# Cross keys stacked by transfers through memory, with two banks to an instruction and new orders, in a decoder layer

**Profiler page.** One profiled execution on the slowest core, in us unless ns is written; L12 is line 12 of the kernel. 1 busy time (PEld: TensorE's weight loads), 2 busy tenths in 40 slices (PEclk: granted clock), 3 DMA queues, 4 the chain that ended last, 5 costly groups with the idle time before them and its releaser, 6 DMA issues.

```text
span 117.2 us, 3454 instructions; the slowest of 8 cores (116.2 to 117.2 us)
## 1 busy us (share of the span) xinstructions
PE 102.4 (87%) x1419; PEld 82.8 (71%) x1419; DVE 89.2 (76%) x189; ACT 74.5 (64%) x168; POOL 41.8 (36%) x81
## 2 busy tenths in 40 slices
PE   6978977989999979999978889799999997999900
PEld 2357967969678859668777675558756996999900
DVE  4406999999897688489898999995298479656891
ACT  4437882996852498953488697967987537347400
POOL 2736019446891058990040000000044028005821
PEclk9999999999999999999999999999999999999995
DMA  2889970000000000099600000000000000000022
GB/s 76 195 197 319 317 243 4 8 0 3 6 3 3 8 3 3 6 281 294 236 3 0 6 0 3 0 8 0 8 0 0 6 0 0 6 0 3 3 90 90
DMA packets 3792, 7.11 MB, mean 61 GB/s; under 512 B 512, under 2 KB 2112, under 8 KB 3648
## 3 DMA queue, kind: packets, MB, share of 16 engines
q1 hardware_dynamic: 3488, 4.53, 13.1%
q0 software_dynamic: 288, 2.36, 6.2%
HBM read 6.29 MB, written 0.52 MB: 58 GB/s over the span
## 4 chain that ended last, share of the span: by engine, by line
PE 56%; DVE 21%; ACT 7%; issue 4%; POOL 4%; DMA 4%; SPq 1%; POOLq 1%
PE psum L507 17%; PE psum L673 11%; DVE neg_max L927 8%; PE psum L725 5%; PE psum L516 4%; PE psum L616 4%; PE psum L596 4%; ACT probs L818 4%; DMA probs<-halves_dram 4%; PE psum L652 3%; PE psum L739 3%; PE psum L655 2%; DVE r L999 2%; DVE bn L986 1%; POOL rstd_y L1069 1%
## 5 line engine op out<-in xcount | busy, mean ns | idle before, releaser
L927 DVE TENSOR_REDUCE neg_max<-psum 128x6 f32<-128x768 f32 (+1 forms) x32 | 34.0, 1087 | 1.1 <-PE psum L616 0.5
L818 ACT ACTIVATE probs<-psum 128x384 f32<-128x384 f32 (+1 forms) x64 | 30.8, 547 | 3.8 <-PE psum L655 2.9
L1069 POOL TENSOR_TENSOR rstd_x<-spread_x,half 128x1 f32<-128x1 f32 x8 | 4.9, 613 | 39.9 <-DVE spread_x L988 39.9
L1079 POOL TENSOR_SCALAR_AFFINE_SELECT probs<-probs 128x256 f32<-128x256 f32 x32 | 12.6, 422 | 5.4 <-ACT probs L818 5.3
L1073 POOL TENSOR_TENSOR stack_ck<-hidden,stack_q 128x256 fp32r<-128x256 f32 x7 | 5.1, 735 | 14.0 <-ACT stack_q L833 13.9
L507 PE MATMUL psum<-w_whole,o_turned 64*128 64x256 f32 x64 | 9.9, 390 | 0.1
L829 ACT ACTIVATE x_in<-psum 128x256 f32<-128x256 f32 x12 | 4.4, 385 | 7.5 <-PE psum L725 4.1
L616 PE MATMUL psum<-stack_ck,stack_q 64*128 64x256 f32 x64 | 7.3, 310 | 1.3 <-ACT stack_q L755 0.6
L673 PE MATMUL psum<-probs,values_cv 128*32 128x256 f32 x128 | 8.4, 384 | 0.0
L968 DVE TENSOR_TENSOR hidden<-x_in,psum 128x256 f32<-128x256 f32 x12 | 4.8, 417 | 3.4 <-ACT x_in L829 3.4
L616 PEld LDWEIGHTS psum<-stack_ck,stack_q 64*128 64x128 f32 x64 | 4.8, 185 | 3.4 <-issue 1.6
(11 more groups left out here) (144 smaller groups left out, 300.9 us busy)
## 6 DMA issues: line engine op xcount, KB each, us to landing
gate_up<-gate_up_dram POOLq DMA_DIRECT2D x1, 1536.0 KB, 8.8
down_w<-down_dram POOLq DMA_DIRECT2D x1, 768.0 KB, 11.4
o_un<-x_turned_dram SPq DMA_DIRECT2D x2, 256.0 KB, 4.2
probs<-halves_dram SPq DMA_DIRECT2D x4, 128.0 KB, 3.8
r<-ctx_turned_dram SPq DMA_DIRECT2D x2, 256.0 KB, 7.4
x<-blocks_dram SPq DMA_DIRECT2D x2, 256.0 KB, 8.2
x_in<-x_dram SPq DMA_DIRECT2D x1, 512.0 KB, 9.5
w_whole<-blocks_dram SPq DMA_DIRECT2D x2, 256.0 KB, 9.0
```

Of the source, the lines that this page charges most:

```text
L818: nc.scalar.activation(probs[:, slot, 0:width], bank_of(step)[:, 0:width], ACT.Exp, scale=CROSS_SCALE if what[0] == "c" else SELF_SCALE).t ...
L927: nc.vector.tensor_reduce(of_both, two_banks(step)[:, :, 0:(512 if what[0] == "c" else 3 * P)] .rearrange("p i (t k) -> p i t k", t=blocks ...
L1069: nc.gpsimd.tensor_tensor(rstds[which][:, t:t + 1], spread[which][:, t:t + 1], half[:], ALU.pow).then_inc(sem["rstd"], 1)
L1079: nc.gpsimd.affine_select(out=on_diagonal, in_=on_diagonal, compare_op=ALU.is_ge, fill=0.0, base=0, pattern=[[0, 2], [1, P]], channel_mult ...
```

**Starting point.**

| what | value |
|---|---|
| time, median of 3 | 119.96 us (119.95 to 122.0) |
| the profiled execution's own time | 118.88 us |
| its span on the slowest core | 117.2 us |
| granted TensorE clock of that core | 0.985 |
| TensorE busy | 102.4 us, 87% |
| VectorE busy | 89.2 us, 76% |
| ScalarE busy | 74.5 us, 64% |
| GpSimd busy | 41.8 us, 36% |
| the chain that ended last, by engine | PE 56%, DVE 21%, ACT 7%, issue 4%, POOL 4%, DMA 4% |

**Task.**

```python
x = layernorm(x + self_attention(x, w_qkv, w_o))        # causal, scores / 16
x = layernorm(x + cross_attention(x, ctx, Wq, bq, Wk, bk, Wv, bv, Wo, bo))   # scores / 4
x = layernorm(x + (silu(x @ wg.T) * (x @ wu.T)) @ wd.T)  # hidden 768, int weights / 127
```

**Change tried.**

1. The cross keys of both sequences (`ck0`, `ck1`) are no longer stacked by TensorE. ScalarE drains the projection with its bias into a new buffer `raw_ck`, GpSimd makes the high part and the remainder from it, two transfers spill both to device memory, and six transfers fill the stacked rows from there. The rows of ones and zeros are written once, early, by two transfers (`pad`).
2. An exponential, and the causal mask behind it, takes both heads of a pair in one instruction. The self projections of queries and keys are drained together, as are the two value tiles of a sequence.
3. The first two weight transfers hold a half of the queries' and the keys' weights each. Some high parts are made on VectorE and GpSimd.
4. The tables of all engines are new.

```diff
+SPILLED = ['ck0', 'ck1']
+STACKED = {"q": (0, 0, 1), "k": (1, 0, 0)}
+TRANSFERS = {"pad": 2, "spill": 2, "fill": 6}
...
     "pe": """
-        project.s0.0@01 project2.s0.0 project.s0.1@23 project2.s0.1 stack.sq0.0@45 stack.sk0.0@67 project.s1.0@01
...
-        project2.cq0.0 exps.s1.5@01 weigh.s1.0@6 stack.cq0.0@27 exps.s1.6@34 weigh.s1.1 exps.s1.7@05 scores.c0.0@12
-        weigh.s1.2@7 scores.c0.1@34 normalise.s1.0@56 scores.c0.2@01 weigh.s1.3 project.ck1.0@23 turn.s1.0@45
...
-        maxima.c0.0@67 stack.ck1.1@23 scores.c0.4@01 stack.ck1.0@45 value.cv.0@67 transpose.x1.2@23 value2.cv.0
...
+        project.s0.0@01 project2.s0.0 project.s0.1@23 project2.s0.1 stack.sq0.0@45 project.s1.0@67 stack.sk0.0@01
...
+        turn.s0.0@01 project.ck0.0@34 normalise.s0.1@56 project2.ck0.0 output.s0.0@27 turn.s0.1@01 exps.s1.1@56
...
+        project.cq0.0@07 exps.s1.7@56 project2.cq0.0 weigh.s1.2@1 normalise.s1.0@23 stack.cq0.0@45 weigh.s1.3
+        scores.c0.0@67 scores.c0.1@45 turn.s1.0@23 project.ck1.0@01 normalise.s1.1@23 scores.c0.2@67 project2.ck1.0
...
+        stack.cq1.1@23 exps.c0.3@67 maxima.c0.1@01 scores.c1.0@45 scores.c1.1@01 scores.c1.2@23 weigh.c0.0@6
     "act": """
-        round.x0.0 round.sq0.0 round.sk0.0 round.sq1.0 round.sk1.0 round.x1.0 project.sk0.0 project.sq0.0 round.sv.0
...
+        round.x0.0 round.sk0.0 round.sq1.0 project.s0.0.1 stack.sq0.1 stack.sk0.1 project.s1.0 stack.sk0.2.3
...
     "dve": """
-        const.clear.0.1 roundlo.x0.0 roundlo.sk0.0 roundlo.x1.0 project.sk0.0 project.sq0.0 const.copies.0
...
+        const.clear.0.1 roundlo.x0.0 round.sq0.0 roundlo.sq0.0 round.sk1.0 roundlo.sk1.0 roundlo.sq1.0 round.x1.0
...
     "pool": """
-        const.select.0 ones.cv.0 roundlo.sq0.0 roundlo.sq1.0 roundlo.sk1.0 const.mask.0 roundlo.ctx1.0 roundlo.ctx0.0
...
+        const.select.0 roundlo.sk0.0 const.mask.0 roundlo.x1.0 round.sv.0 roundlo.sv.0 round.cv.0 round.ctx1.0
+        round.ck.0 roundlo.ck.0 ones.cv.0 round.cq.0 ones.sv.0 exps.s0.0 roundlo.ctx0.0 exps.s0.1.3.2.5.4.6.7
+        exps.s1.0 roundlo.cq.0 roundlo.cv.0 high.ck0.0.1 project.ck0.0.1 exps.s1.1.2 stats.s0.1.0 exps.s1.3
+        roundlo.ctx1.0 exps.s1.4.5.6.7 high.ck1.0 load.ffn.0 high.ck1.1 project.ck1.1.0 stats.s1.1.0 residual.x1.3.1.0
...
     "sp": """
-        maxima.s0.0.1 maxima.s1.0.1 maxima.c0.0.1 maxima.c1.0.1 store.y0.0.1 store.y1.0.1
+        pad.ck.0 maxima.s0.0.1 maxima.s1.0.1 spill.ck0.0 fill.ck0.0 maxima.c0.0 spill.ck1.0 fill.ck1.0 maxima.c0.1
+        maxima.c1.0.1 store.y0.1.0 store.y1.0.1
...
-            for name in ("x0", "sq0", "sk0"):
-                load(name)
-            for name in ("sq1", "sk1", "x1", "sv", "ck", "ctx0", "ctx1", "cv"):
+            for name in ("x0", "qk0", "qk1", "x1", "sv", "ck", "ctx0", "ctx1", "cv"):
...
+                if kind == "pad":
+                    for at in range(2):
+                        rows = slice(at * SLOT + MAX_ROW, (at + 1) * SLOT)
+                        sp.dma_start(stacks[what][rows].bitcast(f32), pad_rows[rows].unsqueeze(1).broadcast_to([HD, PAIRS, TOK])).then_inc(sem["padded"], 16)
+                if kind == "spill":
...
+                    for part, t in enumerate(projected[what[1]]):
+                        sp.dma_start(spilled[what][part].rearrange("(m p) t -> p m t", p=P),
+                                     t[:, int(what[2])].bitcast(f32)).then_inc(sem[signal("sp", step)], 16)
+                if kind == "fill":
+                    for wait in ended(sp, "sp", ("spill", what, 0)):
+                        sp.wait_ge(*wait)
+                    for block_of, part in enumerate(STACKED[what[1]]):
+                        heads = spilled[what][part].rearrange("(n a f) t -> a f n t", a=2, f=HD)
+                        for at in range(2):
+                            first = at * SLOT + block_of * HD
+                            sp.dma_start(stacks[what[0:2]][first:first + HD, :, cols(int(what[2]))].bitcast(f32),
+                                         heads[at]).then_inc(sem[signal("sp", step)], 16)
...
+                        if name in SPILLED:
+                            for wait in ended(pe, "sp", ("fill", name, 0)) + ended(pe, "sp", ("pad", name[0:2], 0)):
+                                pe.wait_ge(*wait)
...
+                if kind == "raw":
...
+                    nc.scalar.activation(raw_ck[:, int(what[2]), n, :], bank_of(step)[:, 0:SEQ], ACT.Identity,
+                                         bias=b_qk[:, at:at + 1]).then_inc(sem["raw"], 1)
...
-                    nc.scalar.activation(probs[:, slot, 0:width], bank_of(step)[:, 0:width], ACT.Exp,
+                    nc.scalar.activation(probs[:, slot:slot + 2, 0:width], two_banks(step)[:, :, 0:width], ACT.Exp,
...
+                if kind == "high":
...
+                    nc.gpsimd.tensor_copy(projected["k"][0][:, int(what[2]), n, :], raw_ck[:, int(what[2]), n, :]).then_inc(sem["high_pool"], 1)
+                if kind == "project":
...
+                    nc.gpsimd.tensor_tensor(low, raw_ck[:, int(what[2]), n, :], high.bitcast(f32), ALU.subtract).then_inc(sem["drained_pool"], 1)
```

More of the change, by code:

```diff
@@ L55 @@
[L55 to L59, removed]
@@ L65 @@
[L65 to L69, removed]
@@ L70 @@
[L70 to L74, removed]
@@ L75 @@
-        chunk.1.3@34 down.0.4 chunk2.1.3.2 chunk.1.4@67 down.0.5 chunk.1.5@34 chunk2.1.4.5 down.1.0@15
-        down.1.1.2.3.4.5
+        project.s0.0@01 project2.s0.0 project.s0.1@23 project2.s0.1 stack.sq0.0@45 project.s1.0@67 stack.sk0.0@01
+        project2.s1.0 stack.sk0.1@45 scores.s0.0@23 stack.sq0.1@01 scores.s0.1@67 scores.s0.2@45 scores.s0.3@23
+        stack.sk1.0@01 project.s1.1@67 scores.s0.4@45 project2.s1.1 maxima.s0.0@23 stack.sq1.0@01 scores.s0.5@45
+        scores.s0.6@23 stack.sk1.1@67 scores.s1.0@01 stack.sq1.1@45 scores.s0.7@23 exps.s0.0@67 scores.s1.1@01
@@ new lines @@
+        exps.s0.1@45 scores.s1.2@23 value.sv.0@67 maxima.s0.1@01 scores.s1.3@45 exps.s0.2@23 scores.s1.4@01
+        value2.sv.0 exps.s0.3@45 scores.s1.5@23 exps.s0.4@01 weigh.s0.0@6 maxima.s1.0@45 exps.s0.5@23 scores.s1.6@01
+        exps.s0.6@45 weigh.s0.1 exps.s0.7@23 scores.s1.7@01 exps.s1.0@45 normalise.s0.0@67 weigh.s0.2@2 weigh.s0.3
+        turn.s0.0@01 project.ck0.0@34 normalise.s0.1@56 project2.ck0.0 output.s0.0@27 turn.s0.1@01 exps.s1.1@56
+        output.s0.1 maxima.s1.1@34 output.s0.2 exps.s1.2@01 output.s0.3 value.sv.1@34 exps.s1.3@56 value2.sv.1
@@ new lines @@
+        exps.s1.4@01 exps.s1.5@56 weigh.s1.0@2 transpose.x1.1@34 transpose.x1.0@01 weigh.s1.1 exps.s1.6@34
+        project.cq0.0@07 exps.s1.7@56 project2.cq0.0 weigh.s1.2@1 normalise.s1.0@23 stack.cq0.0@45 weigh.s1.3
+        scores.c0.0@67 scores.c0.1@45 turn.s1.0@23 project.ck1.0@01 normalise.s1.1@23 scores.c0.2@67 project2.ck1.0
+        output.s1.0@45 turn.s1.1@23 output.s1.1 scores.c0.3@01 output.s1.2.3 stack.cq0.1@23 value.cv.0@67
+        maxima.c0.0@01 value2.cv.0 transpose.x1.3@45 transpose.x1.2@01 exps.c0.0@23 scores.c0.4@45 scores.c0.5@67
@@ new lines @@
+        exps.c0.1@01 project.cq1.0@23 scores.c0.6@45 project2.cq1.0 scores.c0.7@01 exps.c0.2@67 stack.cq1.0@45
+        stack.cq1.1@23 exps.c0.3@67 maxima.c0.1@01 scores.c1.0@45 scores.c1.1@01 scores.c1.2@23 weigh.c0.0@6
+        weigh.c0.1 exps.c0.4@45 scores.c1.3@01 exps.c0.5@67 normalise.c0.0@23 scores.c1.4@45 maxima.c1.0@01
+        exps.c0.6@67 exps.c0.7@23 scores.c1.5@01 scores.c1.6@45 weigh.c0.2@6 scores.c1.7@01 exps.c1.0@23 weigh.c0.3
+        exps.c1.1@45 turn.c0.0@23 maxima.c1.1@01 normalise.c0.1@67 value.cv.1@23 output.c0.0@01 turn.c0.1@67
@@ L82 @@
[L82 to L91, removed]
@@ L92 @@
-        split.1.3.2 gate.1.4.5 split.1.4.5
+        round.x0.0 round.sk0.0 round.sq1.0 project.s0.0.1 stack.sq0.1 stack.sk0.1 project.s1.0 stack.sk0.2.3
+        stack.sq0.2.3 stack.sk1.0.1 project.s1.1 maxima.s0.0 stack.sq1.1.0 round.ctx0.0 stack.sk1.2.3 stack.sq1.3.2
+        exps.s0.0.1 maxima.s0.1 exps.s0.2 value.sv.0 exps.s0.3.4 maxima.s1.0 exps.s0.5.6.7 exps.s1.0 raw.ck0.0.1
+        maxima.s1.1 exps.s1.1.2.3 value.sv.1 exps.s1.4 transpose.x1.1.0 exps.s1.5.6.7 project.cq0.0.1 stack.cq0.1
@@ new lines @@
+        unweigh.s1.1 turn.s1.0 raw.ck1.0.1 turn.s1.1 maxima.c0.0 stack.cq0.3.2 transpose.x1.3.2 exps.c0.0.1
+        project.cq1.0.1 exps.c0.2 stack.cq1.1.0 maxima.c0.1 exps.c0.3 unweigh.c0.0 exps.c0.4.5 maxima.c1.0 exps.c0.6.7
+        exps.c1.0 unweigh.c0.1 turn.c0.0 maxima.c1.1 exps.c1.1.2.3.4.5.6.7 transpose.x2.0.1 turn.c1.0 table.silu.0
+        gate.0.0 split.0.0 gate.0.1.2 split.0.1 gate.0.3.4 transpose.x2.3.2 split.0.2 gate.0.5 split.0.3.5 gate.1.0
+        split.0.4 gate.1.1.2 split.1.0.1.2 gate.1.3.4 split.1.3 gate.1.5 split.1.4.5
@@ L100 @@
[L100 to L104, removed]
@@ new lines @@
+        scores.s0.4 project.s1.1 scores.s0.5.6 scores.s1.0 scores.s0.7 scores.s1.1 gather.s0.1 scores.s1.2.3.4
+        gather.s1.0 scores.s1.5.6 unweigh.s0.0 scores.s1.7 normalise.s0.0 unweigh.s0.1 gather.s1.1 turn.s0.0
```

(83 more changed lines are left out.)

112 lines of the change are left out of this document (59 added, 53 removed).

**After the run.** Change in run time: +8.0%.

The changed kernel takes 129.7 us (median; the runs of the kernel before on the same chip 120.0 us), a ratio of 1.080 with a 95% interval of 1.074 to 1.086: slower, by about 9.6 us.

What follows compares the result with a forecast made beforehand. TensorE was taken to bound the kernel, 102.4 us busy of 117.2 us. The sum was 119.96 - 2.0 (selection steps) - 0.7 (remainder) - 1.0 (ScalarE) + 1.2 (relay waits) = 117.5 us, range 114.8 to 121.8.

Steps and rivals of the forecast that it cites:

- four selection steps of 0.49 us: Stacking of the cross keys on TensorE: eight matmuls a step, on the chain of waits; removing four gives back 2.0 us.
- The idle time of the kernel before: TensorE's idle time: some 5 us ahead of the first projection, 3 us behind the last product, about 7 us between.
- a GpSimd remainder: At the start, the second GpSimd remainder of 0.74 us on the chain goes to a faster engine; gives 0.7 us.
- ScalarE's relief by the merged exponentials: 32 exponential instructions fewer take 5 us off ScalarE, key drains more; 1.0 us counted for the gaps it ends.
- The first relay's end: First sequence's cross keys through memory: 3 us for the spill, 5 us for the fill, ending at 52 to 53 us.
- I count 1.2 us of waiting for both together: Cross stages: waiting added by both relays, the second running while the feed-forward weights load; 1.2 us.
- just late: First fill, ending at 52 to 53 us, against first cross scores taken to start near 51.7 us.
- The strongest way to slower: Second fill, slowed by the weight load, and the first each stop TensorE 3 to 4 us: 123 us; slower by over 2% 0.23.

**Why the prediction was wrong.**

The prediction said 117.5 us and most likely faster; the kernel took 129.7 us, 8.0% more than before. The main cause is that transfers which TensorE needs now run long and across one another in the first cross stage: the keys' way through memory, and a 2.36 MB weight load moved from 47 to 58 us, on top of the 8 KB of row maxima that the logits need. TensorE stood 8.2 us for them on the slowest core, where the kernel before had no such wait. With the cross keys stacked by TensorE again and the load back at its old time (the selection steps put where TensorE had nothing to do) the kernel took 121.0 us, 1.1% over the kernel before. Moving only the load in the kernel before cost 4.2%, and moving it in the 121.0 us kernel cost 2.1%; taking only the relay out of the changed kernel, with its selection steps put back, gave back 2.3 points (126.5 us), and taking only the load out of it gave back 3.3 points (125.8 us).

Point by point:

- That TensorE bounds the kernel, and that four selection steps of 0.49 us leave it, was right: it runs 32 matmuls fewer. It was still busy longer, 106.4 us against 102.4 on the slowest cores, because the clock fell: with idle matmuls in its waits the clock stayed full, and the other work took 102.4 us. The idle time of the kernel before was read with a wrong split, at little cost. It is 1.2 us ahead of the first projection (the warm-up matmuls there count as busy), 5.7 us behind the last product and 7.9 us in between, where the forecast had 5, 3 and 7.
- The forecast had a GpSimd remainder leave the start for a faster engine and gain 0.7 us. It was not gained. A new copy that fills the pad rows takes 1.42 us on VectorE, ahead of the remainder of the first projection, and TensorE stood 1.5 us for that. These are VectorE's rows there, in the timeline of the changed kernel:

```profile
8.20 0.20 DVE L900 COPY ident_between<-ident_between 64x192 bf16<-64x192 bf16 x1
8.42 1.42 DVE L901 COPY pad_rows<-one_row 128x512 f32<-128x512 f32 x1
9.85 0.50 DVE L902 COPY causal<-causal 64x128 bf16<-64x128 bf16 x1
10.38 0.69 DVE L963 TENSOR_TENSOR projected_lo<-psum,projected_hi 128x512 fp32r<-128x512 f32 x1
```

  The first self scores came 1.3 us later (14.8 against 13.5 us, medians of the cores), though this was made up by 29 us. With the copy left out, in the 121.0 us kernel, they start at 13.7 us, so even then nothing of the 0.7 us is seen.
- ScalarE's relief by the merged exponentials was put at 5 us, and 1.0 us of it was counted. The exponentials together take 28.3 us against 17.2 + 13.6 = 30.8 us, so the relief is 2.5 us. The durations add up to 29.3 us against 35.0 us (32 of 915 ns, 64 of 547 ns), which is 5.7 us less, about as forecast. But the single instructions had overlapped for 4.2 us and the merged ones overlap for 1.0 us, which the forecast did not see. None of it is seen in the time: the 121.0 us kernel has the merged instructions, its ScalarE is busy for 69.5 us against 74.5 us, and it is no faster than the kernel before. This is the group of the changed kernel (line, minimum/median/maximum ns, first and last start, forms):

```profile
L861 ACT ACTIVATE probs<-psum x32: 783/914/1032, 25.2 to 98.3; 128x768 f32<-128x768 f32 x16, 128x1024 f32<-128x1024 f32 x16
```

- The first relay's end was forecast well, in part by luck. A fill that ends at 52 to 53 us was forecast, and it ended at 52.6 us on the slowest core. But from the first issue to the landing the spill took 3.8 us in place of 3, and the fill 7.9 us in place of 5. Its six issues stand one behind another on one queue:

```profile
44.65 4.28 SPq L473 DMA_DIRECT2D stack_ck<-spilled_ck  x6
```

  What made up for it is that the projection was drained from 38.1 us and GpSimd was done at 40.8 us: its two high parts took 0.40 us each, where each pass had been put at 0.74 us or more.
- The step that failed is "I count 1.2 us of waiting for both together". On the slowest core TensorE stood 4.3 us for the two fills and 3.9 us for the first cross stage's maxima, 8.2 us in all. Three things were wrong in this term. First, the fill was compared with the wrong row. The first cross scores of the kernel before do not start near 51.7 us; the piece at 51.68 us on its chain is their second step, and the first starts at 50.44 us in the timeline of the same core:

```profile
50.44 0.45 PE L616 MATMUL psum<-stack_ck,stack_q 64*128 64x256 f32 x4
...
51.61 0.51 PE L616 MATMUL psum<-stack_ck,stack_q 64*128 64x256 f32 x4
```

  A fill that ends at 52 to 53 us is thus not "just late" but 1.6 to 2.6 us late, more than the whole term, and 2.19 us were measured. Second, the load was set against the second relay only, not against the 8 KB of maxima, which are issued 3.5 us after it and which the logits of the whole stage need. That was readable in the diff: `load.ffn` moved behind `high.ck1.0`, which waits for the second projection at 57 us, while the maxima go out at 60 us. Third, each wait was priced at its own length, without the granted clock behind it. With idle matmuls in the waits the clock stayed full and the kernel took 128.2 us, a ratio of 1.070 in place of 1.080, so the clock is a small part of the loss.
- The strongest way to slower had the right actors for the relay, a second fill slowed by the weight load and TensorE stopped twice, and gave 123 us. It put 3 to 4 us on each fill, where 2.2 us each were measured, and it lacked the third stop, the longest.

What remains open: how the relay's cost splits over the two sequences, since the run with only the first sequence's relay gave one comparable time; what the relay costs alone in the order of the 121.0 us kernel, which was not run; and how the 2.5 points between the two kernels without a relay and with the late load split over the copy for the pad rows and the place of the selection steps.

**What to carry to other kernels.**

When a change moves a bulk load, list every small transfer that is issued while the load runs and ask who waits for it: here 8 KB became 5 us of a 120 us kernel. A relay through device memory is priced as a chain (last producer, spill, six issues, landing; 12 us here for 512 KB out and 768 KB back), and here, where it replaced 2 us of TensorE work, it lost at both places of the bulk load that were tried. To find when the consumer needs the result, take its first instruction from the timeline: the chain shows only the pieces that ended last. Relief of an engine that ended few gaps gained nothing here (ScalarE, 7% of the chain, 5 us less busy in the 121.0 us kernel).

**What the runs showed of the hardware.**

- A small transfer was held up by a large one that was issued on another queue before it. The transfer records of the traces give, for the 8 KB of the first cross stage's maxima, 1.3 to 1.4 us from the start of the issue to the end of the last piece on every core of the kernel before, of the kernel with no load, and of the two kernels with an early load. With the load 2.8 to 3.7 us ahead of them it is 4.3 to 7.0 us on every core of the six kernels that have this. In the kernel before with the load moved, on its slowest core, the eight pieces of 1 KB wait from the issue at 60.1 us until 65.4 us; the load's pieces of 12 KB run from 59.6 to 65.7 us and those of 6 KB from 64.7 to 67.8 us. The Trainium skill, "DMA: Bandwidth & Descriptors", section "Queues, rings and completion order", says that each of the 16 engines takes turns between its queues only after a whole packet, typically 9 to 17 descriptors. The trace agrees in kind: the small pieces start only when those of 12 KB are nearly all done, 4.2 to 5.5 us after their issue on the cores of that kernel.
- A longer transfer was held up too. The first fill, landed 4.1 us after its last issue in the changed kernel, took 12.9 us with the load beside it, on the slowest core. It differs from core to core: there the first cross scores start at 58.9 to 59.9 us on four cores and at 51.7 to 54.5 us on the other four.
- TensorE's granted clock fell between its two levels, 2.4 and 1.2 GHz, behind waits as short as these. In the kernel before with the load moved it was 1.00 up to 64 us, with TensorE idle for 4.9 us before 67.8 us, and 0.72 and 0.65 in the stretches of 64 to 70 and 70 to 75 us; a mean of 0.65 is some 70% of the stretch at half speed. With idle matmuls in the waits of the changed kernel it was 1.00 in all of them. The Trainium skill, "TensorE: Matmul & The Clock Gate", section "HAM oscillation — how this bites in real kernels", tells of a kernel whose products wait for transfers and start again at the slow clock after each wait; the traces agree. Here holding the clock up gave back only about 1 point.
- A copy of one column to 512 on VectorE took 1.4 us on seven cores of the changed kernel and 0.76 us on one. On the slowest core, with 1.42 us, the bf16 copy of 64x128 behind it took 0.50 us, where the same copy took 0.18 us in the kernel before. Why was not tried.
